# A transformer layer on one core: the FFN of the first batch started at its first ready group, the second batch's preparation set between its blocks

## The chip, the cores and the metric

One core of a Trainium2 chip runs the whole program. The metric is the device time of one execution in microseconds (us).

## What is computed

```python
emb = silu(_sin_emb(timestep)) @ W_ada + b_ada
scale, shift = split(emb[:, None, :], 2, axis=-1)
x = _ln(src) * (1.0 + scale) + shift          # src: (2, 1024, 256)
q, k, v = x @ Wq + bq, x @ Wk + bk, x @ Wv + bv   # 16 heads of 16
scores = einsum('bhqd,bhkd->bhqk', q / sqrt(16), k) + attention_bias
probs = softmax(where(src_mask, -inf, scores))
ctx = einsum('bhqk,bhkd->bhqd', probs, v)
x = x + (ctx @ Wo + bo)
h = _ln(x) * g2 + beta2
ff = _gelu2(h @ W1 + b1) @ W2 + b2            # 256 -> 1024 -> 256, _gelu2(a) = a * sigmoid(1.702 a)
return x + ff
```

All inputs are float32. The attention of all 32 heads (2 batches of 16) takes the first 608 us or so; the change touches only what comes behind it.

## The kernel before, in words

The tokens are worked in four **groups** k = 0 to 3 of 512 tokens: k // 2 is the batch b, k % 2 the group g within it. The kernel has one instruction stream for each engine, written out by hand in the order in which the engine runs it; semaphores carry the order between engines. The streams of the last part:

- **TensorE (PE)** finishes the last head (`values`, then `back`, L559 to 566, a transpose of the last head's raw context), then for each group multiplies the transposed context with Wo (`project(k)`, L1093 to 1109), transposes the normed rows (`transpose_xn(k)`, L1112 to 1120), and only when all four groups are through begins the FFN: a loop over the two batches, in which `up` is 2 x 8 blocks of six matmuls into PSUM banks 0 to 3 in turn (L1149) and `down` is 2 groups of 96 matmuls (L1164). Each product is made of three: high x high, high x low and low x high part, where a low part is the value less its rounded high part (`EXACT`, L869).
- **ScalarE (ACT)** makes the high parts of the transposed context (`copy_ctxT`, L936) and of the weights (`split_weight`, L963), saves the last head's raw context (`save_raw`, L557), on which `back` waits, takes the root of the variance (L943), norms the rows (`normalise_x2`, L947), copies out the transposed normed rows twice (`copy_hT`, L958: one whole, one rounded), and in the FFN alternates the sigmoid of a block (L991) with the rounded copy of a gated block (L996).
- **VectorE (DVE)** makes the low parts of the context (`split_ctxT`, L1013) and of the rows (`split_hT`, L1054), scales b1 for the sigmoid (L1062), adds each projection to the residual and takes its moments (`add_and_norm`, L1023 to 1040: two sums with the statistics of two tiles each, the aggregates, a `tensor_scalar` on four columns at L1036, then behind ACT's root a reciprocal at L1039 and the `scalar_tensor_tensor` on four columns at L1040), and in the FFN the gating (L1081) and the sums of the down results (L1089).
- **GpSimd (POOL)** adds the row of bo to the four groups (`add_rows`, L900), makes the low parts of W1 and W2 (L908, L911), adds the row of b2 to each group when its normed rows are there, and in the FFN makes the low part of each gated block (L921).
- **SyncE** only loads the two rows and stores each group's output.

Before the FFN, PE's order is project(0), transposes of the context of group 2, project(1), those of group 3, project(2), transpose_xn(0), project(3), transpose_xn(1), (2), (3). Norm k + 1 cannot begin on DVE before norm k is through, since `add_and_norm` waits in the middle of its body for ACT's root:

```python
variance = mean_var3[:, tiles[0]:tiles[-1] + 1, 1]
nc.vector.tensor_scalar(variance, variance, EPS, None, ALU.add).then_inc(var3_ready, 1)
dve.wait_ge(std3_ready, k + 1)
```

A gated block lives in `unsplit`, four buffers; `gated_split` counts POOL's low parts, and the gating of block n waits until POOL is through with block n - 4. Block n of `up` waits for the gating of block n - 4, whose bank it takes.

## Time and profile before

| | |
|---|---|
| three runs | 745.57 us median (745.43 to 746.65) |
| the profiled execution | 744.61 us |
| its span, first to last instruction | 742.6 us |
| instructions | 17378 |
| busy, share of the span | PE 93%, ACT 78%, POOL 75%, DVE 74% |

Busy times are of single engines and overlap. Matmuls are pipelined, so that a row of many matmuls is read by the distance from its start to that of the next row, not by the sum of its durations. The granted clock (PEclk) is TensorE's, 1.00 being 2.4 GHz and 0.50 being 1.2 GHz. The names in the trace are those of the memory: `gated_hi` stands also for the transposed context, which lies in it, `ctx_all` for the normed rows, `v_all` for the residual sum, and `banks` for PSUM.

### The profile page before, as it was taken

Reading aid. Unit: us, or ns where it says so; the run is one execution under the profiler, and the core shown is the slowest. Engines: PE = TensorE matmul, PEld = TensorE weight load, DVE = VectorE, ACT = ScalarE, POOL = GpSimd, SP = SyncE. Lnnn points to the kernel's source line nnn. Section 1 sums busy time; section 2 is a strip of 40 time slices with the busy share of each in tenths; the row PEclk is TensorE's granted clock in tenths of the full one; section 3 lists DMA queues with packets and bytes.
Section 4 is the critical chain, followed back from the end, with each engine's and each line's share of the span. In section 5 each row is a group of like instructions: output and inputs, shape, how many; then the busy total and the mean of one; then the engine's idle time right before and its main releaser. Section 6 shows DMA issues by size and latency. Waiting matters only on the chain.

```text
span 742.6 us, 17378 instructions
## 1 busy us (share of the span) xinstructions
PE 688.9 (93%) x5640; PEld 466.0 (63%) x5640; DVE 546.1 (74%) x1005; ACT 575.8 (78%) x821; POOL 558.3 (75%) x290
## 2 busy tenths in 40 slices
PE   2788889999999999999999999999999997699997
PEld 1454556666666666666666666666666666579897
DVE  4775778888878788888788888888888868761331
ACT  2487778888888888888888888888888884891450
POOL 4007599988988998888989988889899846573470
PEclk9799999999999999999999999999999999799999
DMA  8975598998889898999888999888989840000001
GB/s 277 371 252 177 177 346 284 278 301 297 286 275 288 279 290 278 280 316 286 280 283 287 280 278 316 287 284 276 287 285 281 277 138 1 0 1 29 29 0 56
DMA packets 68441, 172.53 MB, mean 232 GB/s; under 512 B 9408, under 2 KB 26304, under 8 KB 68416
## 3 DMA queue, kind: packets, MB, share of 16 engines
q1 hardware_dynamic: 66304, 164.86, 69.3%
q10 hardware_dynamic: 1152, 4.19, 1.5%
q0 software_dynamic: 960, 3.15, 1.2%
q8 instruction: 15, 0.25, 0.1%
q14 instruction: 10, 0.08, 0.0%
HBM read 161.69 MB, written 10.49 MB: 232 GB/s over the span
## 4 chain that ended last, share of the span: by engine, by line
PE 81%; DVE 7%; POOL 4%; ACT 4%; issue 2%; DMA 1%; SPq 0%; DVEq 0%; ACTq 0%; POOLq 0%
PE banks L764 30%; PE banks L776 17%; PE banks L747 16%; PE banks L1164 6%; PE banks L1149 5%; POOL ring L624 3%; DVE big L673 3%; PE banks L744 2%; PE banks L520 2%; ACT ctx_all L947 1%; PE banks L564 1%; PE banks L238 1%; PE banks L495 1%; ACT unsplit L958 1%; DVE shift L1040 1%
## 5 line engine op out<-in xcount | busy, mean ns | idle before, releaser
L624 POOL TENSOR_TENSOR ring<-ring,neg_mask 128x1024 f32<-128x1024 f32 x224 | 472.5, 2148 | 57.0 <-DMA ring<-in_bias 56.8
L657 DVE CUSTOM_DVE_ANT_0 ring<-banks,ring 128x1024 f32<-128x1024 f32 x256 | 312.1, 1220 | 80.8 <-issue 59.2
L697 ACT ACTIVATE ring<-ring,neg_max 128x1024 f32<-128x1024 f32 x256 | 294.4, 1150 | 36.2 <-DVE neg_max L657 29.7
L764 PEld LDWEIGHTS banks<-ident,ring 128*128 128x128 f32 x2048 | 228.2, 140 | 96.3 <-issue 44.6
L764 PE MATMUL banks<-ident,ring 128*128 128x128 f32 x2048 | 276.5, 275 | 11.1 <-DVE big L673 6.0
L718 ACT ACTIVATE big<-banks 128x512 f32<-128x512 f32 x320 | 181.7, 588 | 33.2 <-PE banks L764 33.1
L747 PE MATMUL banks<-k_st,q_st 128*128 128x512 bf16 x512 | 153.2, 381 | 2.6 <-DVE big L477 1.1
L776 PE MATMUL banks<-big,v_st 128*32 128x256 f32 x2048 | 136.4, 385 | 0.0
L673 DVE COPY big<-banks 128x512 f32<-128x512 f32 x192 | 131.7, 686 | 2.5 <-PE banks L764 2.5
L776 PEld LDWEIGHTS banks<-big,v_st 128*32 128x32 f32 x2048 | 53.7, 109 | 43.5 <-issue 21.0
L747 PEld LDWEIGHTS banks<-k_st,q_st 128*128 128x128 bf16 x512 | 42.4, 98 | 50.8 <-DVE neg_max L657 24.3
L921 POOL TENSOR_TENSOR gated_lo<-unsplit,gated_hi 128x512 fp32r<-128x512 f32 x32 | 40.8, 1303 | 30.8 <-ACT gated_hi L996 30.0
L991 ACT ACTIVATE sig<-banks,cols 128x512 f32<-128x512 f32 x32 | 22.0, 691 | 26.1 <-PE banks L1149 25.9
L520 PE MATMUL banks<-big 128*128 128x512 f32 x64 | 31.7, 647 | 5.9 <-DVE big L477 5.1
L1081 DVE SCALAR_TENSOR_TENSOR unsplit<-banks,cols,sig 128x512 f32<-128x512 f32 x32 | 23.9, 751 | 17.8 <-ACT sig L991 16.5
L638 POOL TENSOR_TENSOR big<-big 128x512 bf16<-128x512 f32 x4 | 4.6, 1156 | 41.6 <-ACT big L346 41.6
L1089 DVE TENSOR_TENSOR v_all<-banks,v_all 128x512 f32 x8 | 5.5, 691 | 39.2 <-PE banks L1164 39.2
L520 PEld LDWEIGHTS banks<-big 128*128 128x128 f32 x64 | 12.8, 207 | 22.6 <-issue 13.8
L657 DVE DVE_READ_ACCUMULATOR2_ANT neg_max<- 128x1 f32 x256 | 21.2, 83 | 0.0
L996 ACT ACTIVATE gated_hi<-unsplit 128x512 fp32r<-128x512 f32 x32 | 20.0, 626 | 1.3 <-DVE unsplit L1081 1.3
L1149 PE MATMUL banks<-hT_hi,w_hi 128*128 x64 | 20.4, 401 | 0.6 <-DVE unsplit L1081 0.6
L1149 PE MATMUL banks<-hT_lo,w_hi 128*128 x64 | 20.0, 395 | 0.0
(121 smaller groups left out, 543.4 us busy)
## 6 DMA issues: line engine op xcount, KB each, us to landing
ring<-in_bias SPq DMA_DIRECT2D x248, 512.0 KB, 4.5
q_st<-q_parts SPq DMA_DIRECT2D x64, 96.0 KB, 4.0
ring<-in_bias ACTq DMA_DIRECT2D x8, 512.0 KB, 16.4
k_st<-k_parts SPq DMA_DIRECT2D x64, 64.0 KB, 3.8
k_st<-k_parts SPq DMA_DIRECT2D x32, 96.0 KB, 3.8
ctx_all<-in_x SPq DMA_DIRECT2D x2, 1024.0 KB, 10.1
big<-in_mask SPq DMA_DIRECT2D x2, 1024.0 KB, 20.8
w<-in_W POOLq DMA_DIRECT2D x2, 1024.0 KB, 13.8
```

Of the source, the lines that this page charges most:

```text
L520: last = nc.tensor.matmul(banks[:, 2 + n % 2, :], w[:, kc, c * P:(c + 1) * P], xT[k % 2][:, kc, :], start=(kc == 0), stop=(kc == DC - 1))
L624: pool.tensor_tensor(ring[:, t, :], ring[:, t, :], neg_mask[:, bass.ds(u // H, 1), t, :].rearrange("p o k -> p (o k)"), ALU.add).then_inc( ...
L657: nc.vector.tensor_tensor_reduce(out=ring[:, t, :], in0=banks[:, s:s + 2, :].rearrange("p b n -> p (b n)"), in1=ring[:, t, :], scale=-1.0, ...
L673: nc.vector.tensor_copy(pts[parity][:, HALF:T, t * P:(t + 1) * P], banks[:, pt_bank(1, t), :].rearrange("p (k q) -> p k q", k=HALF))\
L697: act.activation(ring[:, t, :], ring[:, t, :], ACT.Exp, scale=-1.0, bias=neg_max[:, parity, t:t + 1]).then_inc(probs_ready, 1)
L718: act.activation(pts[parity][:, half * HALF:(half + 1) * HALF, t * P:(t + 1) * P], banks[:, pt_bank(half, t), :].rearrange("p (k q) -> p k ...
L747: last = nc.tensor.matmul(banks[:, s + c, :], q_st[:, parity, t * P:(t + 1) * P], k_st[:, parity, c * 512:(c + 1) * 512], start=t not in P ...
L764: last = nc.tensor.transpose(banks[:, pt_bank(half, t), k * P:(k + 1) * P], ring[:, t, kt * P:(kt + 1) * P], ident[:, :])
L776: last = nc.tensor.matmul(banks[VW * j:VW * (j + 1), 6, 0:QW], v_st[:, parity, kt, :], pts[parity][:, kt, j * QW:(j + 1) * QW], start=(kt ...
L921: pool.tensor_tensor(gated_lo[g][:, f, :], unsplit[:, f % STAGED, :], gated_hi[g][:, f, :].bitcast(F32), ALU.subtract)\
L1149: last = nc.tensor.matmul(banks[:, f % UP_BANKS, :], (w_1_hi, w_1_lo)[left][:, kc, f * P:(f + 1) * P], h.rearrange("p o n -> p (o n)"), st ...
L1164: last = nc.tensor.matmul(banks[:, UP_BANKS + i, j * D:(j + 1) * D], (gated_hi[g], gated_lo[g])[left][:, f, t * P:(t + 1) * P], (w_2_hi, w ...
```

## The change

- The FFN of batch 0 no longer waits for all groups. PE runs project(2) in two halves with transpose_xn(0) between them, then the first two blocks of up(0, 0), transpose_xn(1), the other six blocks, project(3), up(0, 1), down(0, 0), transpose_xn(2) and (3), down(0, 1), and then batch 1's up and down.
- DVE runs b1's scaling after the norms of batch 0. The sums of projections 2 and 3 come inside the gating of batch 0, behind blocks 3 and 6 of each group; their variances and shifts come behind it, ahead of the sums of the down results.
- ACT makes the high parts of W1 and W2 earlier: W1 right behind that of Wo, W2 ahead of `save_raw`. The root (Sqrt) of group 1 is taken ahead of the change to the Sigmoid table, those of groups 2 and 3 behind batch 0's activations, with a change of table each way.
- POOL adds the row of bo to batch 1 behind the low parts of the weights, and the row of b2 to a batch behind the low parts of its gated blocks.
- The transposed context moves from the memory of `gated_0_hi` to that of batch 1's hT; hT is one tensor for each batch and part; `transpose_xn(1)` goes to banks 6 and 7, (2) and (3) to banks 0 to 3.
- The loops over the two batches (Fori) on PE, ACT, DVE and POOL are written out.

Two bodies that the diff moves without a change are left out below: that of `up(b, g, blocks)` is the old loop body at L1149, that of `down(b, g)` the one at L1164. `variance_x2`, `shift_x2`, `gate` and `add_down` likewise hold the old statements.

```diff
+        hT_1 = [sb(f"hT_1_{part}", [P, NG * DC, GN], F32R) for part in ("hi", "lo")]
...
-        hT_hi, hT_lo = (sb(f"hT_{part}", [P, B, NG * DC, GN], F32R) for part in ("hi", "lo"))
+        hT_0 = [sb(f"hT_0_{part}", [P, NG * DC, GN], F32R) for part in ("hi", "lo")]
...
-        ctxT_hi, ctxT_lo = gated_0_hi[:, 0:NG * DC, :], gated_0_hi[:, NG * DC:2 * NG * DC, :]
+        hT_hi, hT_lo = zip(hT_0, hT_1)
+        ctxT_hi, ctxT_lo = hT_1
...
+        def xn_bank(k, c):
+            return (0, 6, 0, 2)[k] + c
...
-            for k in range(GROUPS):
-                pool.wait_ge(x1_back[k // NG], 16)
-                add_rows(k, b_o, x1_biased)
+            def bias_x1(b):
+                pool.wait_ge(x1_back[b], 16)
+                for g in range(NG):
+                    add_rows(NG * b + g, b_o, x1_biased)
...
+            bias_x1(0)
             pool.wait_ge(pt_ready[1], T + T * U)
             pool.wait_ge(w_hi_ready, 2)
...
+            bias_x1(1)
             pool.sem_inc(gated_split, STAGED)
-            with pool.Fori(0, B) as b:
...
+            for b in range(B):
+                split_gated(b)
+                for k in range(NG * b, NG * (b + 1)):
+                    pool.wait_ge(xn_ready, k + 1)
+                    add_rows(k, b_2, x2_biased)
...
+            def deviation_x2(k):
+                act.wait_ge(var3_ready, k + 1)
+                act.activation(rstd3[:, GT * k:GT * (k + 1)], mean_var3[:, GT * k:GT * (k + 1), 1],
+                               ACT.Sqrt).then_inc(std3_ready, 1)
             def normalise_x2(k):
...
-            act.activation(rstd3[:, 0:1], ident[:, 0:1], ACT.Sqrt)
-            copy_ctxT(0)
-            copy_ctxT(1)
-            save_raw(act, U - 1)
-            split_weight(w_1_hi, w_1)
-            copy_ctxT(2)
-            normalise_x2(0)
-            copy_ctxT(3)
-            split_weight(w_2_hi, w_2)
-            normalise_x2(1)
-            copy_hT(0)
-            normalise_x2(2)
-            copy_hT(1)
-            normalise_x2(3)
-            act.activation(sig[:, 0, 0:1], ident[:, 0:1], ACT.Sigmoid)
-            copy_hT(2)
-            copy_hT(3)
-            act.wait_ge(b_1s_ready, 1)
-            act.sem_inc(sig_ready, 2)
-            with act.Fori(0, B) as b:
+            def activate(b):
...
+            split_weight(w_1_hi, w_1)
+            act.activation(rstd3[:, 0:1], ident[:, 0:1], ACT.Sqrt)
+            copy_ctxT(0)
+            copy_ctxT(1)
+            split_weight(w_2_hi, w_2)
+            save_raw(act, U - 1)
+            copy_ctxT(2)
+            deviation_x2(0)
+            normalise_x2(0)
+            copy_ctxT(3)
+            copy_hT(0)
+            deviation_x2(1)
+            act.activation(sig[:, 0, 0:1], ident[:, 0:1], ACT.Sigmoid)
+            normalise_x2(1)
+            copy_hT(1)
+            act.wait_ge(b_1s_ready, 1)
+            activate(0)
+            deviation_x2(2)
+            deviation_x2(3)
+            normalise_x2(2)
+            normalise_x2(3)
+            act.activation(sig[:, 0, 0:1], ident[:, 0:1], ACT.Sigmoid)
+            act.wait_ge(gated_split, STAGED + NG * FC)
+            copy_hT(2)
+            copy_hT(3)
+            activate(1)
...
-            def add_and_norm(k):
+            def add_proj(k, i):
                 b, g = divmod(k, NG)
                 dve.wait_ge(x1_biased, k + 1)
-                for i in range(2):
-                    dve.wait_ge(proj_ready, 2 * k + i + 1)
-                    pair = x2[:, b, g * GT + 2 * i:g * GT + 2 * i + 2, :]
-                    nc.vector.tensor_tensor(
-                        pair, banks[:, 4 + 2 * g + i, :].rearrange("p (c d) -> p c d", c=2), pair,
-                        ALU.add).then_inc(x2_ready, 1)
-                    dve.wait_ge(x2_ready, 4 + 2 * k + i + 1)
-                    for c in range(2):
-                        t = g * GT + 2 * i + c
-                        last = nc.vector.bn_stats(stats3[:, b * T + t, :], x2[:, b, t, :])
+                dve.wait_ge(proj_ready, 2 * k + i + 1)
+                pair = x2[:, b, g * GT + 2 * i:g * GT + 2 * i + 2, :]
+                nc.vector.tensor_tensor(
+                    pair, banks[:, 4 + 2 * g + i, :].rearrange("p (c d) -> p c d", c=2), pair,
+                    ALU.add).then_inc(x2_ready, 1)
+                dve.wait_ge(x2_ready, 4 + 2 * k + i + 1)
+                for c in range(2):
+                    t = g * GT + 2 * i + c
+                    last = nc.vector.bn_stats(stats3[:, b * T + t, :], x2[:, b, t, :])
                 step(last)
-                tiles = range(b * T + g * GT, b * T + (g + 1) * GT)
-                for t in tiles:
...
+            def variance_x2(k):
...
+            def shift_x2(k):
...
+            def gate(b, g, late_sums):
+                for f in range(FC):
+                    n = FC * NG * b + FC * g + f
+                    dve.wait_ge(gated_split, n + 1)
+                    dve.wait_ge(sig_ready, 2 + n + 1)
+                    nc.vector.scalar_tensor_tensor(unsplit[:, f % STAGED, :], banks[:, f % UP_BANKS, :],
+                                                   b_1[:, f:f + 1], sig[:, f % 2, :],
+                                                   ALU.add, ALU.mult).then_inc(gated_ready, 1)
+                    if f in late_sums:
+                        add_proj(NG + g, late_sums.index(f))
...
+            def add_down(b, g):
+                dve.wait_ge(x2_biased, NG * b + g + 1)
...
             split_ctxT(0)
             split_ctxT(1)
             invert_sums(dve, U - 1)
             normalise(dve, U - 1)
+            for i in range(2):
+                add_proj(0, i)
+            variance_x2(0)
+            shift_x2(0)
+            split_ctxT(2)
+            for i in range(2):
+                add_proj(1, i)
+            variance_x2(1)
+            split_hT(0)
+            shift_x2(1)
+            split_ctxT(3)
+            split_hT(1)
             nc.vector.tensor_scalar(b_1s, b_1, 1.702, None, ALU.mult).then_inc(b_1s_ready, 1)
-            add_and_norm(0)
-            split_ctxT(2)
-            add_and_norm(1)
-            split_ctxT(3)
-            add_and_norm(2)
-            split_hT(0)
-            add_and_norm(3)
-            split_hT(1)
+            gate(0, 0, (3, 6))
+            gate(0, 1, (3, 6))
+            variance_x2(2)
+            variance_x2(3)
+            shift_x2(2)
+            shift_x2(3)
+            add_down(0, 0)
             split_hT(2)
             split_hT(3)
+            add_down(0, 1)
             dve.wait_ge(hT_split, DC * GROUPS)
-            with dve.Fori(0, B) as b:
...
+            for g in range(NG):
+                gate(1, g, ())
+            for g in range(NG):
+                add_down(1, g)
...
+            def project(k, halves=range(2)):
...
-                for i in range(2):
+                for i in halves:
...
+            def up(b, g, blocks=range(FC)):
+                pe.wait_ge(hT_split, DC * NG * b + DC * (g + 1))
+                for f in blocks:
...
+            def down(b, g):
+                pe.wait_ge(gated_split, STAGED + FC * NG * b + FC * g + FC)
...
             transpose_ctx(pe, 2)
             project(1)
             transpose_ctx(pe, 3)
...
-            project(2)
+            project(2, (0,))
             transpose_xn(0)
+            project(2, (1,))
+            pe.wait_ge(w_1_split, 1)
+            up(0, 0, range(2))
+            pe.wait_ge(x2_ready, 4 + 2 * NG)
+            transpose_xn(1)
+            pe.wait_ge(ctxT_lo_ready, DC * GROUPS)
+            up(0, 0, range(2, FC))
+            pe.wait_ge(hT_saved, DC * NG)
             project(3)
...
-            pe.wait_ge(ctxT_lo_ready, DC * GROUPS)
-            transpose_xn(1)
-            pe.wait_ge(x2_ready, 4 + 2 * GROUPS)
+            up(0, 1)
+            pe.wait_ge(w_2_split, 1)
+            pe.wait_ge(x2_ready, 4 + 2 * (NG + 1))
+            down(0, 0)
+            pe.wait_ge(gated_ready, UP_BANKS + NG * FC)
             transpose_xn(2)
             transpose_xn(3)
-            pe.wait_ge(w_1_split, 1)
-            pe.wait_ge(w_2_split, 1)
-            with pe.Fori(0, B) as b:
...
+            down(0, 1)
+            pe.wait_ge(hT_saved, DC * GROUPS)
+            for g in range(NG):
+                up(1, g)
+            for g in range(NG):
+                down(1, g)
```

## Rows read from the trace of the kernel before

**Rows 1.** Stretches: us, busy time of each engine, granted clock, DMA share, GB/s

```profile
614.89:653.79 38.90, 27.15 (x171) 24.74 (x171) 30.35 (x69) 27.80 (x47) 21.18 (x8) 0.87 0.00 0
653.79:738.27 84.48, 84.47 (x552) 77.66 (x552) 27.97 (x38) 36.88 (x62) 40.82 (x32) 1.00 0.06 19
```

**Rows 2.** Chain that ended last, the FFN: start, us, what

```profile
693.44 21.79 PE banks L1149 x96
...
715.23 23.04 PE banks L1164 x192
```

**Rows 3.** PE in order of time, the longer idle times, with their releaser

```profile
633.59 0.80 PE L1104 MATMUL banks<-w_o_hi,gated_hi 128*128 128x256 f32 x2 [5.45 <-DVE gated_hi L1013]
...
645.11 1.97 PE L1118 MATMUL banks<-ident,ctx_all 128*128 128x128 f32 x8 [3.11 <-ACT ctx_all L947]
...
653.79 0.73 PE L1149 MATMUL banks<-hT_hi,w_hi 128*128 x2 [0.58 <-DVE unsplit L1081]
```

**Rows 4.** In order of time: the last save_raw, and project(0)

```profile
614.46 0.38 ACT L557 ACTIVATE raw_ctx<-banks 128x256 f32<-128x256 f32 x1 [1.93 <-PE banks L776]
...
615.09 0.48 PE L1104 MATMUL banks<-w_o_hi,gated_hi 128*128 128x256 f32 x2
```

**Rows 5.** PE in order of time: eight transposes between project(0) and project(1)

```profile
618.04 1.03 PE L589 MATMUL banks<-ident,ctx_all 128*128 128x128 f32 x8
618.83 0.48 PE L1104 MATMUL banks<-w_o_hi,gated_hi 128*128 128x256 f32 x2
```

**Rows 6.** Chain that ended last, ACT's pieces: start, us, what

```profile
622.91 2.08 ACT ctx_all L947 x4
...
625.95 1.80 ACT w_hi L963
...
634.45 0.67 ACT unsplit L958
...
645.07 1.28 ACT L979
```

**Rows 7.** POOL in order of time: the rows of bo, the low parts of the weights

```profile
612.90 4.73 POOL L900 TENSOR_TENSOR v_all<-v_all,b_o 128x1024 f32<-128x1024 f32 x2
...
617.59 4.60 POOL L908 TENSOR_TENSOR w_lo<-w,w_hi 128x2048 fp32r<-128x2048 f32 x1
...
627.83 4.49 POOL L911 TENSOR_TENSOR w_lo<-w,w_hi 128x2048 fp32r<-128x2048 f32 x1 [5.63 <-ACT w_hi L963]
```

**Rows 8.** DVE in order of time, 615 to 633 us

```profile
615.82 1.84 DVE L1062 TENSOR_SCALAR cols<-cols 128x8 f32<-128x8 f32 x1
...
617.57 0.68 DVE L1023 TENSOR_TENSOR v_all<-banks,v_all 128x512 f32<-128x512 f32 x1
...
620.87 1.36 DVE L1036 TENSOR_SCALAR mean_var<-mean_var 128x4 f32<-128x4 f32 x1
...
622.71 0.16 DVE L1040 SCALAR_TENSOR_TENSOR shift<-mean_var,rstd 128x4 f32<-128x4 f32 x1
622.79 1.28 DVE L1013 TENSOR_TENSOR gated_hi<-banks,gated_hi 128x512 fp32r<-128x512 f32 x2
...
628.09 4.25 DVE L1040 SCALAR_TENSOR_TENSOR shift<-mean_var,rstd 128x4 f32<-128x4 f32 x1
```

**Rows 9.** The first gating on DVE, the sigmoids of the page, POOL's first batch

```profile
652.98 1.41 DVE L1081 SCALAR_TENSOR_TENSOR unsplit<-banks,cols,sig 128x512 f32<-128x512 f32 x2 [0.33 <-DVE hT_lo L1054]
...
L991 ACT ACTIVATE sig<-banks,cols 128x512 f32<-128x512 f32 x32 | 22.0, 691 | 26.1 <-PE banks L1149 25.9
...
654.48 20.12 POOL L921 TENSOR_TENSOR gated_lo<-unsplit,gated_hi 128x512 fp32r<-128x512 f32 x16 [6.99 <-ACT gated_hi L996]
```

**Rows 10.** Stretches, PE alone: us, busy time, granted clock, DMA share, GB/s

```profile
41.02:44.40 3.38, 1.73 (x5) 1.00 0.60 211
...
641.50:644.90 3.40, 0.49 (x5) 1.00 0.00 0
644.90:648.30 3.40, 3.19 (x12) 0.51 0.00 0
```

More of the change, by code:

```diff
@@ L956, in copy_hT @@
                         act.wait_ge(hT_split, DC * (k - 1) + c + 1)
-                    for dst in (unsplit[:, c, :], hT_hi[:, k // NG, i, :]):
-                        last = act.activation(dst, banks[:, 4 * (k // NG) + i, :], ACT.Identity,
+                    for dst in (unsplit[:, c, :], hT_hi[k // NG][:, i, :]):
+                        last = act.activation(dst, banks[:, xn_bank(k, c), :], ACT.Identity,
                                               scale=g_2[:, c:c + 1], bias=beta_2[:, c:c + 1])
@@ L1093, in _ @@
+            for g in range(NG):
+                add_down(1, g)
         @block.tensor
         def _(pe):
-            def project(k):
+            def project(k, halves=range(2)):
                 g = k % NG
                 pe.wait_ge(ctxT_lo_ready, DC * k + DC)
-                for i in range(2):
+                for i in halves:
                     pe.wait_ge(x2_ready, 2 * k + i + 1)
@@ L1109, in project @@
                     last.then_inc(proj_ready, 1)
-            back(pe, U - 1)
             def transpose_xn(k):
@@ L1117, in transpose_xn @@
                     for i in range(GT):
-                        last = nc.tensor.transpose(banks[:, 4 * b + DC * g + c, i * P:(i + 1) * P],
+                        last = nc.tensor.transpose(banks[:, xn_bank(k, c), i * P:(i + 1) * P],
                                                    xn[:, b, g * GT + i, c * P:(c + 1) * P], ident[:, :])
                 last.then_inc(hT_ready, 1)
+            def up(b, g, blocks=range(FC)):
+                pe.wait_ge(hT_split, DC * NG * b + DC * (g + 1))
+                for f in blocks:
+                    pe.wait_ge(gated_ready, FC * NG * b + FC * g + f + 1)
+                    for n, (left, right) in enumerate(EXACT):
+                        for kc in range(DC):
+                            last = nc.tensor.matmul(
+                                banks[:, f % UP_BANKS, :], (w_1_hi, w_1_lo)[left][:, kc, f * P:(f + 1) * P],
+                                (hT_hi, hT_lo)[right][b][:, DC * g + kc, :],
+                                start=(n == 0 and kc == 0), stop=(n == len(EXACT) - 1 and kc == DC - 1))
+                    last.then_inc(up_ready, 1)
+            def down(b, g):
+                pe.wait_ge(gated_split, STAGED + FC * NG * b + FC * g + FC)
+                for i in range(2):
+                    pe.wait_ge(y_ready, 2 * NG * b + 2 * g + i + 1)
+                    for j in range(2):
+                        t = 2 * i + j
+                        for n, (left, right) in enumerate(EXACT):
+                            for f in range(FC):
+                                last = nc.tensor.matmul(
+                                    banks[:, UP_BANKS + i, j * D:(j + 1) * D],
+                                    (gated_hi[g], gated_lo[g])[left][:, f, t * P:(t + 1) * P],
+                                    (w_2_hi, w_2_lo)[right][:, f, :],
+                                    start=(n == 0 and f == 0),
+                                    stop=(n == len(EXACT) - 1 and f == FC - 1))
+                    last.then_inc(down_ready, 1)
+            back(pe, U - 1)
             pe.wait_ge(w_o_split, 1)
@@ L1174 @@
+            down(0, 1)
+            pe.wait_ge(hT_saved, DC * GROUPS)
+            for g in range(NG):
+                up(1, g)
+            for g in range(NG):
+                down(1, g)
 _INS = {
```

86 lines of the change are left out of this document (22 added, 64 removed).

## The prediction, written before the changed kernel was run

> **What bounds the kernel now.** I read the stretches first, then the chain that ended last, then each engine's work in order of time around the places where PE stood idle. In the FFN nothing is to be had: from 653.79 to 738.27 us PE is busy 84.47 of 84.48 us at clock 1.00 [rows 1], and the chain is PE alone, 21.79 us for the 16 blocks of up and 23.04 us for a down phase [rows 2]. That is 1.36 us a block and 11.52 us for half a down phase. Before it, from `back` at 614.89 us, PE is busy 27.15 of 38.90 us, and at a mean clock of 0.87 [rows 1]. So 11.75 us are idle, and more goes to the half clock. The long idle times are 5.45 us ahead of project(3), 3.11 us ahead of transpose_xn(2) and 0.58 us ahead of the fifth block [rows 3]. The first is DVE's: a shift of four columns takes 4.25 us from 628.09, exactly while POOL makes W2's low part from 627.83 in 4.49 us, where the same shift took 0.16 us at 622.71 [rows 7, 8]. The second is the row of norms, one behind the other. The change lets PE work on the FFN of batch 0 during the norms, and removes no PE work, so the sum is: when can PE go on with block 4 of up without stopping, and what is newly put behind that point.
>
> **1. ACT's new order costs 1.6 us at the head.** Before save_raw ACT had stood idle 1.93 us, so its copies were through at 612.53 [rows 4]. Now W1's and W2's high parts come ahead, 1.80 us each [rows 6]: save_raw starts at 612.53 + 3.60 = 616.1 instead of 614.46, and back and project(0) move from 615.09 to 616.7 us.
>
> **2. The first norm.** project(0) runs from 615.09 to 618.04, 2.95 us, and eight transposes take 0.79 us [rows 4, 5]. Its first half is through at 616.7 + 1.5 + 0.1 = 618.3. Before, b1's scaling held DVE for 1.84 us, until 617.66, and the first sum began behind it [rows 8]. That hold goes; the scaling itself then costs some 0.2 us further down. From the first sum to L1036 it is 3.30 us, 617.57 to 620.87 [rows 8], so L1036 issues at 621.6 to 621.8. There it meets POOL. POOL's two adds of batch 1's row of bo began at 612.90 [rows 7]; they move away and W1's low part begins there, then W2's, at 4.49 us each: until 621.9. L1036 at 620.87 took 1.36 us and ended with POOL's W1 part (617.59 + 4.60 = 622.19) [rows 7, 8], so it will again end just behind POOL, at 622.0. POOL then begins the first add of batch 1's bo, 2.36 us by half of 4.73 [rows 7]: until 624.3. ACT's root and the reciprocal lie between 622.23 and 622.71, 0.5 us [rows 8]. The shift thus issues at 622.5, into that add, and ends at 624.4. Here I cost the collision at 1.8 us; without it the shift ends at 622.7, which is the other end.
>
> **3. To block 4 of up.** Behind the shift DVE makes the low parts for project(2), 1.2 us (the 1.28 of two, overlapped) [rows 8]: PE starts project(2) at 625.7. Its first half takes 1.5, transpose_xn(0) 0.8: 628.0; norm 0 (2.08 us on ACT [rows 6]) is through at 626.5 and in time. copy_hT is 4 x 0.67 us [rows 6], until 630.8; the low part 0.7 more, as the other subtraction of 512 columns: 631.5. PE, done with project(2) at 629.5, starts blocks 0 and 1 then: until 634.2. Meanwhile DVE has summed project(1) by 629.1 and does shift 1 by 632.0, POOL being idle from 626.7. ACT takes root 1 (0.2), loads the Sigmoid table (1.28 us [rows 6], with its first use 1.5): 632.5; norm 1: 634.6; PE's transposes: 635.5; copy_hT(1), 2.67: 638.2; low part 0.7 and b1's scaling 0.2: 639.1. Then the first sigmoid, 0.69 us, and from the first gating to block 4 0.81 us, 652.98 to 653.79 [rows 3, 9]. Block 4 starts at 639.1 + 0.7 + 0.8 = **640.6 us** against 653.79: 13.2 us earlier.
>
> The Trainium skill (ScalarE: Activation LUTs, What ACT_TABLE_LOAD costs) puts a change of table at 2.66 us with its drain. Here the first use began 1.3 us after the load's start, so the measurement decides; by the page's figure the gain would be 1.2 us less.
>
> **4. What is put behind that point.** PE takes in project(3), 2.95 us, and transposes of groups 2 and 3, 2 x 0.79 [rows 5]: 4.5 us. These stood ahead of the FFN before. Gain 13.2 - 4.5 = 8.7 us, if PE doesn't stop again.
>
> - The late sums on DVE: a sum with two statistics is 1.4 to 1.65 us (half of 3.30). In eight blocks DVE does 8 x 0.7 (half of 1.41 [rows 9]) + 3.3 = 8.9 us, PE needs 10.9. The gating of block 4, delayed to 646.2, is wanted only by up(0, 1), which follows project(3) at 649. Nothing.
> - POOL's low parts take 20.12 / 16 = 1.26 us a block, under PE's 1.36 [rows 9]. They are done 4.2 us behind the last block (674.60 against 670.41, which is 653.79 + 16.62): now 664.2, with up over at 640.6 + 5.4 + 2.95 + 10.9 = 659.9.
> - Norms 2 and 3 are then ready only just: L1036 twice between POOL's last parts, then shift 2 and shift 3 each behind one of POOL's two adds of b2 (2.36 us each): 666.6 and 669.0. Norm 3 is through at 671.2. PE, through with down(0, 0) at 659.9 + 11.5 = 671.4, needs it at 672.2. The cover is 1 us; one more such collision would cost 1.4 us. I take 0.
> - Both extra table loads, copy_hT(2) and (3) (until about 679) and the sums of down(0, 0) lie beside down(0, 1), which runs from 673.0 to 684.5. Nothing.
> - POOL's b2 rows of batch 1 move behind its low parts, about 710.5 to 715.3; the sums of down(1, ·) that wait for them are wanted by PE from 718. Nothing. SP's stores are issued by the same sums, and the tail is the same.
> - Loops written out: less register work, more code to load. First passes through loop bodies ran without a gap from 653.79 on [rows 1]: nothing, at most 0.3 us each way. The moves in memory cost nothing.
>
> **The sum**: 8.7 less 0.2 for the handovers I rounded, 8.5 us. The profiled execution would go from 744.61 to 736.1 us. The median of the runs stands 0.96 us above it: 745.57 - 8.5 = **737.1 us**. PE would still be idle 1.6 us before back, 1.5 before project(2), 2.0 before block 0, 2.4 before block 4.
>
> **The rivals.**
>
> *A late L1036 (0.25).* It issues 0.1 to 0.3 us ahead of the end of W2's low part. If it misses the moment, it waits out the first add, until 624.3, and the shift the second, until 626.7: 2.3 us more, all on the way to block 4. The same comes about if POOL's queued add is let in first. For the forecast: at 620.87 and 628.09 DVE got in at the end of POOL's instruction [rows 8]. The Trainium skill (SBUF — State Buffer, Practical consequences) says that a DVE instruction with two SBUF inputs, or in a two-port mode, and a GpSimd instruction that reads SBUF exclude each other for the whole instruction, by order of issue. The trace agrees with the block, and that rule speaks against where this change puts the bo rows of batch 1. Time 739.4 us.
>
> *The clock (0.15).* It fell to 0.50 behind a stretch with 0.49 us of work in 3.40, and 8 transposes then took 1.97 us rather than 1.03 [rows 3, 5, 10]; it held at 1.00 through one with 1.73 in 3.38 [rows 10]. The new gaps are at most 2.4 us, between. The mean of 0.87 over 38.90 us [rows 1] is 10.1 us at half clock for two falls, 3.4 of them the second [rows 10], so that a fall lasts 3.4 to 6.7 us and costs half of it, 1.7 to 3.4 us. Time 738.8 to 740.5 us.
>
> *No collision (0.08).* If the shift is let in beside POOL's add, project(2) starts at 624.2, when its transposes are done: 1.5 us better, 735.6 us.
>
> *Slower (0.04).* DVE becomes the bound of batch 0's up: POOL works 1.26 of 1.36 us there, and if each late sum and each of its two statistics had to wait out one of POOL's low parts, 12 instructions would cost up to 15.6 us; DVE's slack of 2 x 2.0 leaves 11.6 us, and the result is 3.1 us slower, 748.7 us. It decides from (8.5 + 4.0) / 12 = 1.04 us a wait. Against: the sum at 617.57 took 0.68 us wholly under POOL's W1 part [rows 7, 8].
>
> *The change doesn't do it (0.03).* Some wait keeps up(0, 0) behind the rest of the norms, and the gap only moves. 745.6 us.
>
> **How the numbers follow.** The forecast has 0.45, with 736.3 to 738.5 as its own range. The range of 8 in 10 takes in the late L1036, the clock, and the lower end: 735.3 to 741.2 us. A difference of 0.2%, 1.5 us, is about what a measurement of this kernel can tell. Faster 0.93, same 0.03, slower 0.04.
>
> **What would show it.** Block 0 of up starts near 631.5 and block 4 near 640.6; PE has three idle times of 1.5 to 2.5 us in 624 to 641 and none behind it; save_raw starts at 616.1; L1036 of group 0 ends with W2's low part and the shift of group 0 takes about 2 us; clock 1.00 from 614 on. Wrong is the forecast if shift 0 ends at 626.7, if a stretch shows 0.50, if PE waits before transpose_xn(3), or if the gating of batch 0 comes slower than 1.36 us a block behind block 6.

## The result, and the profile after

| | before | changed |
|---|---|---|
| median of nine runs each | 745.67 us (744.27 to 747.34) | 741.16 us (740.39 to 744.29) |
| the profiled execution, its span | 744.61, 742.6 us | 740.73, 738.9 us |
| last values to last sum (below) | 127.7 us | 124.8 us |

The ratio is 0.9948, 95% interval 0.9930 to 0.9966: faster by half a percent, clear of noise, or 3.9 us of 745.67 (2.5 to 5.2). Forecast were 8.5 us. The third line is the measure used from here on, the **stretch**: from the start of PE's last `values` (64 matmuls, L776) to the start of DVE's last sum. It leaves the attention out, whose end moved by 1.9 us between two profiles of the changed kernel (e10 below). Of the 3.9 us between the two profiled executions, 2.9 are in the stretch and 0.85 in the start of the last values (610.73 and 609.88 us). A stretch is read from one profiled execution, so it is one draw of that kernel.

The chain that ended last in the changed kernel (start, us, what) shows where PE went slowly and where it didn't:

```profile
616.03 4.28 PE banks L1146 x24
...
626.92 2.71 PE banks L1146 x12
629.62 1.42 PE banks L1159 x8
...
643.93 7.35 PE banks L1169 x24
651.28 2.87 PE banks L1146 x24
654.15 10.91 PE banks L1169 x48
665.06 11.52 PE banks L1183 x96
676.57 1.75 PE banks L1159 x16
678.32 11.51 PE banks L1183 x96
689.83 21.79 PE banks L1169 x96
711.62 23.04 PE banks L1183 x192
```

From project(3) on, which the lines show at 651.28 us, everything takes about what was forecast: 2.87 us for the projection (2.95), 1.75 for both sets of transposes (1.58), and the FFN as in [rows 2], with no wait. Ahead of it project(0) takes 4.28 us where project(3) takes 2.87, and blocks 4 to 7 take 7.35 us where 5.44 were forecast. The stretches of PE alone (us, busy time, granted clock, DMA share, GB/s) show one reason:

```profile
616.80:620.20 3.40, 3.40 (x19) 0.52 0.00 0
623.40:626.90 3.50, 1.62 (x15) 1.00 0.00 0
626.90:630.50 3.60, 3.58 (x18) 0.54 0.00 0
640.60:643.90 3.30, 0.81 (x4) 1.00 0.00 0
643.90:647.40 3.50, 3.47 (x9) 0.55 0.00 0
```

Three times the clock stands at 0.50 (1.2 GHz) for about 3.4 us (below: a **fall**), each time 0.3 to 1.4 us behind the end of one of PE's gaps; the rows read 0.52 to 0.55 because they take in a little at 1.00. PE has four such gaps, and the one of 2.22 us was followed by none. The bracket at the end of a row is the idle time ahead of it:

```profile
615.60 0.44 PE L564 MATMUL banks<-ident,raw_ctx 128*128 128x128 f32 x2 [2.06 <-ACT raw_ctx L557]
...
626.92 0.57 PE L1146 MATMUL banks<-w_o_hi,hT_hi 128*128 128x256 f32 x2 [1.90 <-DVE hT_lo L1034]
...
634.70 0.70 PE L1169 MATMUL banks<-hT_hi,w_hi 128*128 128x512 f32 x2 [2.22 <-issue]
...
643.93 0.94 PE L1169 MATMUL banks<-hT_hi,w_hi 128*128 128x512 f32 x2 [2.52 <-DVE unsplit L1087]
```

The forecast had 1.6, 1.5, 2.0 and 2.4 us for these gaps, so each is 0.1 to 0.5 us longer. The largest error is a slip: step 1 delays `back` by 1.6 us, but the kernel before had a gap of 0.50 us there already, and together they are the 2.06:

```profile
614.89 0.44 PE L564 MATMUL banks<-ident,raw_ctx 128*128 128x128 f32 x2 [0.50 <-ACT raw_ctx L557]
```

DVE in order of time, and behind it POOL, show the second loss. The first norm's `tensor_scalar` (L1057; it was L1036) was to be issued just ahead of the end of W2's low part. It was issued at 622.37, when POOL was already in its first add of bo (620.92 to some 623.3), waited that out, and then shift 0 (L1063) waited out the second:

```profile
622.37 0.99 DVE L1057 TENSOR_SCALAR mean_var<-mean_var 128x4 f32<-128x4 f32 x1
...
623.84 1.82 DVE L1063 SCALAR_TENSOR_TENSOR shift<-mean_var,rstd 128x4 f32<-128x4 f32 x1
```

```profile
616.40 4.55 POOL L927 TENSOR_TENSOR w_lo<-w,w_hi 128x2048 fp32r<-128x2048 f32 x1
620.92 4.72 POOL L906 TENSOR_TENSOR v_all<-v_all,b_o 128x1024 f32<-128x1024 f32 x2
```

### The profile page after: what moved, and what is told of

Same layout as the page of the kernel before. It is cut to its first block, busy times and chain, and to the rows that moved or that the text cites. A ratio compares the mean times of both kernels' runs of the same rounds, so it can differ in the third digit from the quotient of the medians.

```text
span 738.9 us, 17227 instructions
## 1 busy us (share of the span) xinstructions
PE 691.0 (94%) x5640; PEld 467.2 (63%) x5640; DVE 546.6 (74%) x1005; ACT 578.9 (78%) x824; POOL 558.7 (76%) x290
## 4 chain that ended last, share of the span: by engine, by line
PE 83%; DVE 6%; POOL 4%; ACT 2%; issue 2%; DMA 1%; SPq 0%; DVEq 0%; POOLq 0%; ACTq 0%
PE banks L764 30%; PE banks L776 17%; PE banks L747 16%; PE banks L1183 6%; PE banks L1169 6%; POOL ring L624 3%; DVE big L673 3%; PE banks L744 2%; PE banks L520 2%; PE banks L1146 2%; PE banks L564 1%; PE banks L238 1%; PE banks L495 1%; POOL big L638 1%; POOL odd_parts L638 1%
## 5 line engine op out<-in xcount | busy, mean ns | idle before, releaser
L764 PE MATMUL banks<-ident,ring 128*128 128x128 f32 x2048 | 276.6, 275 | 10.9 <-DVE big L673 5.9
L776 PE MATMUL banks<-big,v_st 128*32 128x256 f32 x2048 | 136.4, 385 | 0.0
L776 PEld LDWEIGHTS banks<-big,v_st 128*32 128x32 f32 x2048 | 53.7, 109 | 43.5 <-issue 21.0
L1169 PE MATMUL banks<-hT_hi,w_hi 128*128 128x512 f32 x64 | 20.7, 405 | 4.7 <-DVE unsplit L1087 2.5
L1098 DVE TENSOR_TENSOR v_all<-banks,v_all 128x512 f32<-128x512 f32 x8 | 5.5, 689 | 26.1 <-PE banks L1183 21.3
L1169 PE MATMUL banks<-hT_lo,w_hi 128*128 128x512 f32 x64 | 20.4, 401 | 0.0
## 6 DMA issues: line engine op xcount, KB each, us to landing
w<-in_W POOLq DMA_DIRECT2D x2, 1024.0 KB, 13.7
```

Of the source, the lines that this page charges most:

```text
L764: last = nc.tensor.transpose(banks[:, pt_bank(half, t), k * P:(k + 1) * P], ring[:, t, kt * P:(kt + 1) * P], ident[:, :])
L776: last = nc.tensor.matmul(banks[VW * j:VW * (j + 1), 6, 0:QW], v_st[:, parity, kt, :], pts[parity][:, kt, j * QW:(j + 1) * QW], start=(kt ...
L1169: last = nc.tensor.matmul(banks[:, f % UP_BANKS, :], (w_1_hi, w_1_lo)[left][:, kc, f * P:(f + 1) * P], (hT_hi, hT_lo)[right][b][:, DC * g ...
```

## The experiments

e1 to e4, e5 to e8 and e9 to e12 are three series, the second on another chip, each with its own runs of the kernel before (medians 745.89, 746.11 and 746.55 us), to which the ratios are taken. "Clock" is the number of falls in the run's profile, from the last values to block 8 of up. The expectations call two explanations theory L (the port: while a POOL instruction runs, certain DVE instructions wait for its end, which I call a hold) and theory C (the clock). They end the stretch with the last down, which is the same within 0.02 us for the changed kernel and 0.13 us shorter for the one before (127.54).

| run | median, us | ratio, 95% interval | stretch, us | clock |
|---|---|---|---|---|
| before | 745.67 | 1 | 127.7 | 2 |
| changed | 741.16 | 0.9930 to 0.9966 | 124.8 | 3 |
| e10, changed again | 742.12 | 0.9920 to 0.9954 | 124.6 | 3 |
| e1, bo behind shift 0 | 737.38 | 0.9855 to 0.9892 | 121.1 | 2 |
| e2, save_raw first | 739.41 | 0.9897 to 0.9929 | 122.1 | 2 |
| e3, filled gaps | 740.68 | 0.9916 to 0.9945 | 122.6 | 1 |
| e4, e1 and e2 | 736.10 | 0.9852 to 0.9890 | 117.4 | 0 |
| e5, filled more | 739.89 | 0.9904 to 0.9936 | 121.5 | 0 |
| e6, e4 filled | 736.07 | 0.9852 to 0.9880 | 117.4 | 0 |
| e9, e5 with POOL later | 739.31 | 0.9882 to 0.9917 | 120.7 | 0 |
| e12, bo in pieces | 738.28 | 0.9875 to 0.9910 | 118.4 | 0 |
| e7, before, filled | 746.28 | 0.9993 to 1.0016 | 127.3 | 1 |
| e8, before, W2 late | 745.88 | 0.9988 to 1.0011 | 127.1 | 1 |
| e11, before, POOL clear | 747.23 | 1.0000 to 1.0022 | 128.0 | 2 |

### The port alone: e1

```diff
             .then_inc(w_2_split, 1)
+            pool.wait_ge(shift3_ready, 1)
             bias_x1(1)
```

> One wait more on POOL than the changed kernel: its two adds of batch 1's row of bo wait for shift 0 on DVE (the add is wanted only at the late sums, 20 us later). Measure: from the start of the last values to the end of the last down, 124.8 us in the changed kernel (734.66 - 609.88), 127.5 us before. Theory L (the port: POOL's adds hold L1036 of group 0 for 0.8 us and shift 0 for 1.7 us): both run free, shift 0 ends 2.4 us sooner, project(2) starts 1.9 us sooner, when PE is through with its transposes; the stretch takes 122.9 us and the run 739.3 us. Theory C (the clock: 3 stretches of 3.4 us at 0.50 hold most of what is missing, the port only as far as it makes PE's gaps long): at most 1 us from the port where the first fall still delays the sums, and what comes is a fall that stays away, 1.4 to 1.7 us each.

Both of DVE's instructions ran free:

```profile
623.78 0.17 DVE L1058 TENSOR_SCALAR mean_var<-mean_var 128x4 f32<-128x4 f32 x1
...
624.44 0.16 DVE L1064 SCALAR_TENSOR_TENSOR shift<-mean_var,rstd 128x4 f32<-128x4 f32 x1
```

PE went from its transposes into project(2) without a gap, at clock 1.00:

```profile
626.15 0.48 PE L1147 MATMUL banks<-w_o_hi,hT_hi 128*128 128x256 f32 x2
```

The stretch is 3.7 us shorter, where theory L had given 1.9. Project(2) started 14.9 us behind the start of the last values instead of 17.0, about as theory L had it. It was through, with its transposes, in 4.0 us instead of 5.5, and that is the fall that stayed away. Both theories were right in part. They also look coupled, since the hold on DVE makes the gap behind which the clock fell; but a gap does not always bring a fall there (e10 had one of 1.71 us ahead of project(2) and fell only later).

### The head alone: e2

```diff
-            split_weight(w_2_hi, w_2)
             save_raw(act, U - 1)
+            split_weight(w_2_hi, w_2)
```

> ACT's save_raw ahead of W2's high part, as in the kernel before; all else as changed. PE's gap ahead of back shrinks from 2.06 to 0.5 us. Theory C: the fall in project(0) stays away, project(0) takes 2.95 us instead of 4.28, and with the 1.5 us of the earlier save_raw the first sums are through 2.9 us sooner; L1036 then meets W2's low part and waits for its end (620.9), and shift 0 the first add, until 623.3 instead of 625.7: 2.4 us for the stretch, 122.4 us, run 738.8 us. Theory L alone (no share of the clock): 1.5 us sooner at the head is swallowed by POOL's boundaries, 0 to 1.5 us, 123.3 to 124.8 us.

The gap ahead of back is 0.50 us and project(0) is at full clock. The stretch is 122.1 us, 2.7 less, as theory C had it (122.4), with two falls left, behind the gaps of 2.21 us ahead of project(2) and 2.50 us ahead of block 4. L1057 was issued at 620.89 and held 1.2 us to the end of W2's low part (621.98 is the next instruction's start), and the shift to the end of the first add.

### The clock alone: e3 and e5

Idle matmuls fill PE's gaps; nothing else is changed.

```diff
+            def fill(n, bank):
+                for i in range(n):
+                    nc.tensor.matmul(banks[:, bank, 0:D], w_o_hi[:, 0, 0:P], w_o_hi[:, 1, :], start=True, stop=True)
...
+            pe.wait_ge(w_hi_ready, 1)
+            fill(14, 4)
             back(pe, U - 1)
...
+            pe.wait_ge(x2_ready, 5)
+            fill(11, 4)    # e5: 26
             project(2, (0,))
...
             project(2, (1,))
+            pe.wait_ge(x2_ready, 8)
+            fill(14, 6)
...
-            up(0, 0, range(2, FC))
+            up(0, 0, range(2, 4))
+            pe.wait_ge(hT_saved, DC * NG)
+            fill(18, 6)
+            up(0, 0, range(4, FC))
```

> The changed kernel with idle matmuls (128x256, into a bank that is free there, results unused) in PE's four gaps: 14 ahead of back, 11 ahead of project(2), 14 ahead of block 0, 18 ahead of block 4, 0.12 us each at full clock, so that PE is busy there and no other engine's work changes. Theory C: the granted clock is 1.00 all through, project(0) takes 2.95 us, project(2)'s first half and its transposes 2.3 instead of 3.9, blocks 4 to 7 5.4 instead of 7.2; L1036 is then in time for the end of W2's low part, and the stretch takes 119 to 120.5 us, the run 735 to 737 us, as forecast. Theory L: the gaps are as long as before, the clock counts only in project(0), and at most 2 us come back: 122.8 us or more.

The forecast's 119 to 120.5 us did not come: 122.6. One fall was left (1.96 us of the gap ahead of project(2) stayed unfilled), and L1057 was issued 0.2 us too late even though project(0) ran at full clock.

> e3 with 26 idle matmuls instead of 11 ahead of project(2), since e3's gap there was longer than its filling and a stretch at 0.50 followed. Clock 1.00 all through; POOL's order as in the changed kernel. Theory C with the port as it was priced: what e3's last fall cost (project(2), its transposes and block 0 and 1, 1.2 us) comes back, nothing else: 121.3 us from the start of the last values to the end of the last down (e3: 122.55), 6.2 us under the kernel before, as for a late L1036 at a held clock; run 739.3 us. If L1036 comes in time for the end of W2's low part: 119 us. If the clock had no share beyond the falls that e3 already took away, 122.5 us.

With no fall left the stretch is 121.5 us, 3.3 less than the changed kernel's: that is what its three falls cost. They did not cost alike. By the end of shift 0 the two kernels are only 0.25 us apart (15.78 and 15.53 us behind the start of the last values), because the hold swallowed most of the fall in project(0). From project(2) to block 4 there are 1.4 us, and 1.7 in blocks 4 to 7. The 121.5 us are also what the rival "a late L1036" gives at a held clock (127.7 - 6.2), in part by luck, as said below. POOL and DVE of e5 in order of time:

```profile
618.15 4.62 POOL L927 TENSOR_TENSOR w_lo<-w,w_hi 128x2048 fp32r<-128x2048 f32 x1
622.73 4.75 POOL L906 TENSOR_TENSOR v_all<-v_all,b_o 128x1024 f32<-128x1024 f32 x2
```

```profile
623.12 2.03 DVE L1057 TENSOR_SCALAR mean_var<-mean_var 128x4 f32<-128x4 f32 x1
...
625.64 1.86 DVE L1063 SCALAR_TENSOR_TENSOR shift<-mean_var,rstd 128x4 f32<-128x4 f32 x1
```

L1057 came 0.39 us behind the boundary at 622.73 and took 2.03 us, where it takes 0.17 when nothing holds it (e1).

### Both: e4 and e6

e4 has the edits of e1 and e2; e6 adds `fill(16, 6)` and `fill(18, 6)` in the gaps ahead of blocks 0 and 4.

> The wait of e1 and the order of e2 together. L1036 waits for the end of W2's low part only (620.9), shift 0 runs free and ends at 621.7, 4 us sooner than in the changed kernel; the split of project(2)'s context at 622.9 is ahead of PE, which is through with its transposes near 622.1. Theory L: shift 0 sets block 4, the stretch takes 121 us, 737.4 us. Theory C: what comes depends on how many of the three falls stay away; with none, 118 us and 734 us, with two falls left 121 to 122 us.

> e4 with 16 idle matmuls ahead of block 0 and 18 ahead of block 4, the two gaps it has left. e4's profile was at 1.00 all through (117.4 us, 734.6 us), but its runs lie between 734.5 and 738.0 us. Theory C: what spreads them are falls in those two gaps, so that the runs here lie within 1 us of each other, at 734.5 us. Rival: the spread comes from the attention, and the runs stay 3 us apart with a median near 736.

e4's stretch is 117.4 us, with no fall: theory C's 118, and 7.4 us less than the changed kernel, where e1 and e2 alone have 3.7 and 2.7. Its chain has blocks 4 to 7 in 5.78 us. PE's gap ahead of project(2) is down to 0.71 us; those of 2.23 and 2.52 us ahead of blocks 0 and 4 are still there and brought no fall in this profile, which is of the fastest of the five runs:

```profile
623.77 1.70 PE banks L1147 x12
...
639.23 5.78 PE banks L1170 x24
```

e6 is no faster than e4 (the same stretch, the same median). Its four runs lie 1.7 us apart (734.97 to 736.63) where e4's five lay 3.5 apart, but their median is 736.07, not 734.5: the expectation held for the spread in part, and not for the median. The mean granted clock of each run, taken over the whole execution, speaks for theory C in part: e4's two longest runs (736.87 and 737.99 us) have 0.988 and 0.987, the other three 0.991 or 0.992, and no run of e6 is under 0.990. One fall of 3.4 us is 0.002 of that mean. e4 is the version that beats both kernels, by 1.1 to 1.5% against the one before; it needs no idle work.

### Is it the meeting itself? e9 and e12

e9 gives POOL useless work ahead of W1's low part, on top of e5:

```diff
             pool.wait_ge(w_hi_ready, 2)
+            pool.tensor_tensor(w_1_lo[:, 0, 0:D], w_1[:, 0, 0:D], w_1_hi[:, 0, 0:D].bitcast(F32), ALU.subtract).then_inc(extra, 1)
+            pool.wait_ge(extra, 1)
```

> e5 (22 idle matmuls ahead of project(2) instead of 26), and POOL makes the low part of W1's first 256 columns once more ahead of the whole: useless work of some 0.7 us (256 of 2048 columns at 4.6 us, and its start). In e5 L1036 of group 0 was issued at 623.12, 0.4 us behind the end of W2's low part, and waited out the first add of bo; shift 0 waited out the second. Theory L with the narrow meeting: more work on POOL makes the kernel faster. W2's low part ends behind the issue of L1036, L1036 gets in there, shift 0 waits for the first add only; 1.6 us less, 119.9 us from the start of the last values to the end of the last down (e5: 121.47), run 738.2 us. If the meeting doesn't decide, the run stays at e5's 739.9 us or is 0.7 us slower.

```profile
614.97 0.74 POOL L924 TENSOR_TENSOR w_lo<-w,w_hi 128x256 fp32r<-128x256 f32 x1
...
620.35 4.62 POOL L929 TENSOR_TENSOR w_lo<-w,w_hi 128x2048 fp32r<-128x2048 f32 x1
624.92 4.76 POOL L906 TENSOR_TENSOR v_all<-v_all,b_o 128x1024 f32<-128x1024 f32 x2
```

```profile
624.28 0.72 DVE L1059 TENSOR_SCALAR mean_var<-mean_var 128x4 f32<-128x4 f32 x1
...
625.49 1.85 DVE L1065 SCALAR_TENSOR_TENSOR shift<-mean_var,rstd 128x4 f32<-128x4 f32 x1
```

The `tensor_scalar` is now ahead of the boundary (624.92), gets in there and ends at 625.00. Shift 0 ends 14.2 us behind the start of the last values (627.34 - 613.14) where e5 had 15.5 (627.50 - 611.97): 1.3 us sooner for 0.8 us more work on POOL. The stretch gained 0.75 us of the 1.6 expected, since the 22 idle matmuls, which ended at 629.43, had become what project(2) waited for; the low part it needs would have been there at some 628.6 (1.26 us behind shift 0, as in e5). The medians, 739.31 and 739.89, do not tell the two apart; the traces do.

e12 cuts the two adds into eight of one tile.

```diff
-                    add_rows(NG * b + g, b_o, x1_biased)
+                    if b == 0:
+                        add_rows(NG * b + g, b_o, x1_biased)
+                        continue
+                    for t in range(GT):
+                        x2_t = x2[:, b, g * GT + t:g * GT + t + 1, :]
+                        piece = pool.tensor_tensor(x2_t, x2_t, over(b_o, 1), ALU.add)
+                    piece.then_inc(x1_biased, 1)
```

> The changed kernel with POOL's two adds of batch 1's row of bo cut into eight of one tile (128x256) each: no wait is added and no order changed. Theory L, the hold lasts for one instruction of POOL and DVE gets in between two: L1036 and shift 0 are held at most 0.7 us each instead of 1.0 and 1.8 us; shift 0 ends 1.5 us or more sooner, the stretch takes 121.5 to 123 us, run 738 to 739.5 us, near e1's 737.4. If a hold lasts as long as POOL has work, shift 0 ends only behind the eighth piece and nothing is gained.

```profile
623.46 0.62 DVE L1063 TENSOR_SCALAR mean_var<-mean_var 128x4 f32<-128x4 f32 x1
...
624.57 0.20 DVE L1069 SCALAR_TENSOR_TENSOR shift<-mean_var,rstd 128x4 f32<-128x4 f32 x1
```

```profile
623.33 5.60 POOL L916 TENSOR_TENSOR v_all<-v_all,b_o 128x256 f32<-128x256 f32 x8
```

The two DVE instructions take 0.62 and 0.20 us where they took 0.99 and 1.82 in the changed kernel and 2.03 and 1.86 in e5, though L1063 was again issued behind the boundary, by 0.13 us; the eight pieces take 5.60 us where two took 4.72. A hold lasts for one instruction of POOL. The stretch is 118.4 us, under the range, because the profile (of the fastest of six runs) had no fall, which I had not expected with gaps of 2.06, 2.23 and 2.52 us. The comparison that leaves the clock out is with e5, which has no fall either: 3.1 us less in the stretch, and shift 0 ends 12.5 instead of 15.5 us behind the start of the last values. That is what both holds cost at a held clock.

### The spread of the runs: e10

> The changed kernel once more, unaltered, for a second profile and more runs: its nine runs lay at 740.4 to 741.2 us (five) and 742.9 to 744.3 us (four). Theory C: where the stretches at half clock fall differs from run to run; a second profile shows other ones, or the same with another start of the attention's end. If a profile of a run above 742.5 us comes, its stretch is 1.5 us or more over 124.8 us; if the spread is the attention's, the stretch is the same and the last values start later.

PE's last values, in the first profile (740.73 us) and in e10's (742.41 us):

```profile
609.88 3.66 PE L776 MATMUL banks<-big,v_st 128*32 128x256 f32 x64
```

```profile
611.79 3.66 PE L776 MATMUL banks<-big,v_st 128*32 128x256 f32 x64
```

e10's stretch is 124.6 us, with three falls, one of them in another place. The 1.7 us between the two executions are the attention's, which ended 1.9 us later. So the spread between these two is not the clock's. Over all fifteen runs of this kernel it may well have a share: those at 743.0 to 744.3 us show a mean clock of 0.984 or 0.985, those at 740.4 to 741.2 us 0.986 to 0.988; but 742.85 us came at 0.986 too.

### The kernel before: e7, e8, e11

e7 has `fill(42, 6)` ahead of project(3) and `fill(22, 4)` ahead of transpose_xn(2).

> The kernel before with 42 idle matmuls in its gap of 5.45 us ahead of project(3) and 22 in that of 3.11 us ahead of transpose_xn(2). It tells what the clock costs before, against which the change's gain was forecast. DVE and ACT set the norms there, so project(3) at half clock was hidden; the transposes of group 2 (1.97 instead of 1.0 us) and the first blocks were not: theory C gives 1.0 to 1.5 us back, 126.0 to 126.5 us for the stretch (127.54), run 744.3 us. If the clock cost as much there as in the changed kernel, 4 to 5 us.

The stretch is 127.3 us (127.7 before) and the run is the same (0.9993 to 1.0016). The fall of 6.8 us in which project(3) ran before (0.50 from 631.3 to 638.2 us) is gone, and brought nothing: DVE and ACT set the pace there, and PE at half clock was hidden. The other fall came again (the clock reads 0.52 over 643.0 to 646.5 us), since the second filling began only behind a gap of 3.33 us:

```profile
641.67 3.90 PE L1115 MATMUL banks<-w_o_hi 128*128 128x256 f32 x22 [3.33 <-DVE v_all L1023]
```

So the 1.0 to 1.5 us that were expected for it were not put to the test. The chain of the kernel before goes through ACT's table load there [rows 6], which suggests that this fall cost little as well, but no run shows it.

e8 and e11 keep POOL out of DVE's way in the kernel before; e8 has the first of these two waits, e11 both and `pool.wait_ge(hT_split, 2 * DC)` with the second:

```diff
             pool.wait_ge(w_hi_ready, 3)
+            pool.wait_ge(shift3_ready, 2)
...
+            pool.wait_ge(shift3_ready, GROUPS)
             for k in range(GROUPS):
                 pool.wait_ge(xn_ready, k + 1)
```

> The kernel before with one wait more on POOL: W2's low part waits for shift 1 on DVE, which took 4.25 us beside it. Nothing else is moved. Theory L: shift 1 takes 0.2 us, project(3) starts 4.1 us sooner, and the next of POOL's instructions to meet DVE is W2's low part with L1036 of group 2 (0 to 0.5 us) and the rows of b2 with shift 2 (up to 2.4 us): 123.5 to 125.5 us for the stretch (127.54), run 741.5 to 743.5 us, about as much as the whole change brought. Rival: the wait only moves, since norm 2 is held by ACT and POOL's later start of b2's rows, and the run stays within 1 us of before.

> e8 showed that taking W2's low part out of shift 1's way brought nothing in the kernel before, since POOL's rows of b2 then held shift 2 for 1.7 us and the low part of group 0's hT for 2.1 us. Here those rows wait too, for shift 3 and the low parts of groups 0 and 1, so that POOL meets none of DVE's norms; DVE's, ACT's and PE's orders are those of before. Theory L: 3 to 4 us come back, 123.5 to 124.5 us for the stretch (before 127.67), run 742.5 us, as much as the changed kernel brought by another way. If the norms are bound by ACT and the clock there, less than 1 us.

DVE in e8, and DVE in e11:

```profile
629.88 0.16 DVE L1041 SCALAR_TENSOR_TENSOR shift<-mean_var,rstd 128x4 f32<-128x4 f32 x1
...
635.28 1.81 DVE L1041 SCALAR_TENSOR_TENSOR shift<-mean_var,rstd 128x4 f32<-128x4 f32 x1
637.01 3.43 DVE L1055 TENSOR_TENSOR hT_lo<-unsplit,hT_hi 128x512 fp32r<-128x512 f32 x2
```

```profile
645.01 7.17 DVE L1057 TENSOR_TENSOR hT_lo<-unsplit,hT_hi 128x512 fp32r<-128x512 f32 x3 [3.79 <-ACT hT_hi L961]
```

In e8 shift 1 went from 4.25 us [rows 8] to 0.16, and shift 2 and the low parts of hT paid 1.7 and 2.1 us instead. In e11 all shifts were free, and the low parts of the last groups, three in 7.17 us where two take 1.28, stood beside POOL's delayed rows of b2. Theory L's 2 to 4 us came in neither. Block 4 of up started 42.6 us behind the start of the last values in e8 and 41.8 us in e11, against 43.1 before. So 0.4 and 1.3 us had come; in e11 a fall of 3.4 us just behind block 4 took 1.6 us back (72 matmuls in 18.21 instead of 16.62 us). PE's gap ahead of a transpose grew to 7.18 us in e8, and half clock lasted 13.7 us there and 10.2 us in e11 ahead of block 4. The 4.25 us that the prediction saw as the reason of the longest gap were not to be had by moving POOL alone: the hold moves with POOL's work.

## Why the prediction was wrong

The sign was right, and with it the accounting of PE. The size was twice the measured one. Two steps failed: in step 2, that L1036 gets in ahead of POOL's first add of bo; and, in steps 2 and 3, that PE runs at full clock from 614 us on, which the sum priced at nothing. Both stood among the rivals, at 0.25 and 0.15. What I did not see is that they come together.

1. **The head (step 1)** held: save_raw at 615.14, which is 5.3 us behind the start of the last values; forecast 616.1 - 610.73 = 5.4. Only the gap that it makes ahead of back was given too short (1.6 us for 2.06).
2. **The first norm (step 2) failed twice.** Project(0) was taken at 2.95 us and took 4.28, since the clock fell behind that gap. And the margin of 0.1 to 0.3 us at L1036 was not there: even at full clock (e3, e5, e12) it came 0.1 to 0.4 us behind the boundary. Both sides were off, counted from the start of the last values. L1036 was forecast at 10.9 to 11.1 us and came at 11.15 in all four profiles with a late save_raw and project(0) at full clock (e3, e5, e9, e12). The end of W2's low part was forecast at 11.2 us and came at 10.7 to 11.0, but for e9, where POOL has more to do. POOL's side is also the less certain: its first add of bo starts 3.0 (before) to 3.6 us (e2, e6) ahead of the last values. To forecast the early side of a meeting that close, with 2.3 us on the other, was a coin toss. Measured price at a held clock (e5): shift 0 ends 15.5 us behind the start of the last values where 13.7 (624.4 - 610.73) was forecast; that is 1.9 us, from 15.53 and 13.67.
3. **To block 4 (step 3)**: the durations held (norms 2.08, copies 0.67), the clock did not. Project(2)'s first half and its transposes took 4.1 us rather than 2.3, and blocks 4 to 7 7.35 rather than 5.44. With the whole of the first norm, the falls cost 3.3 us (e5). The handovers between engines were rounded down too far: from project(2) to block 4 e5 needs 15.6 us at full clock where the steps add up to 14.9 and the sum allowed 0.2 more, so 0.5 us are missing.
4. **Behind it (step 4)** all held: late sums hidden, norm 3 through 0.9 us ahead of its transposes, table loads hidden, 4.6 us of moved PE work.

The sum of the stretch is 119.2 forecast (127.7 - 8.5) + 1.9 late L1036 + 0.5 handovers + 3.3 clock = 124.9 us; measured were 124.8. The 3.3 are e5 against the changed kernel; the other two terms split the 2.3 us that e5 lies over the forecast, so that the sum closes by the way it is made. That the rival's price of 2.3 us fits the whole of this remainder is luck: only 1.9 of it are L1036's, since POOL's adds began 0.4 us sooner than forecast. e9 has the very case that was forecast, with L1036 in time, shift 0 behind the first add and the clock at 1.00, and takes 120.7 us. Of the 1.5 us over the forecast, 0.8 are the filling that holds up project(2), and 0.5 are POOL's useless work (shift 0 ends at 14.2 instead of 13.7 us). So with both conditions met the forecast's steps come out to 0.2 us.

The clock rival was priced at one fall. There were three, where the kernel before has two, one of them hidden: the change puts four short gaps on PE's own path. That half clock is free where PE waits anyway (project(3) in e7) and dear where PE leads (e5) was the step missing from the pricing. The Trainium skill (SBUF — State Buffer, Who interferes with whom) says that whichever of the two engines issues first keeps the other out for its whole instruction. These traces agree, and e12 shows that the unit is the single instruction: in pieces of 0.7 us the holds shrank to 0.62 and 0.20 us.

**Open**: the medians differ by more than the stretches (4.5 against 2.9 us). The start of the last values lay between 609.9 and 613.1 us in the profiles, of kernels with the same attention, and nothing here shows whether the change moves it. How three, two or no falls come about in kernels with like gaps (e1, e12) was not settled either; since runs of one kernel differ in it (e4), a single profile tells what falls cost, and not how many a kernel has as a rule.

## What to carry to other kernels

Filling the time in which PE waits for other engines with PE's work pays, but price what is left of the gaps at the clock they may bring: here three falls of 3.4 us on PE's own path cost 3.3 us, and one of 6.8 us where PE doesn't lead cost nothing that e7 could show. Before a long POOL instruction is moved, look for DVE instructions with SBUF operands that will be issued during it; cut it into pieces, or let it wait for them, and check what it meets next. Where the forecast hangs on a meeting within 0.3 us, forecast the mean of both sides or take the meeting out: here that was one wait and one swapped pair of lines, and two and a half times the gain (e4: 1.3% instead of 0.5).

## What the runs showed of the hardware that I had not expected

- The granted clock fell to 0.50 behind gaps of 1.90, 2.06 and 2.52 us, with PE busy 1.62 of 3.50 us ahead of one fall, though it had held through 1.73 of 3.38 us elsewhere [rows 10]. Gaps of the same length also passed without one: 2.22 us in the same profile, 2.06, 2.23 and 2.52 us in e12. Each of these falls lasted about 3.4 us with PE busy.
- Between two POOL instructions DVE's waiting instruction got in every time in the rows shown, though POOL's next one was ready (e9: DVE's ends at 625.00, POOL's next starts at 624.92); 0.8 us of useless POOL work so ended shift 0 1.3 us sooner.
- After an ACT_TABLE_LOAD of 1.28 us the first use began at once, in the new places as well.
